# Scatters by pairs and paced weights in the expert stage, filler products on TensorE, and two pieces of work moved to GpSimd

## The chip, the core and the metric

One core of one Trainium2 chip runs the whole kernel as one program. The metric is the device time of one execution in microseconds (us). An execution that the hardware profiler recorded gives the rows that are read here. TensorE (PE) multiplies matrices, VectorE (DVE), ScalarE (ACT) and GpSimd (POOL) work on tiles, SyncE (SP) issues most of the transfers (DMAs); GpSimd issues the indirect ones, whose rows are picked by a list of indices. TensorE's clock stands at one of two levels, 1.2 or 2.4 GHz; the profile shows which was granted.

## What is computed

Two decoder layers on x of shape (8, 512, 256), 4096 tokens. Layer 0: attention, a correlation block against a context, and a routed mixture of 32 experts (4 per token) with shared experts. Layer 1: a linear recurrence, attention with 16 heads against the context, and a mixture of 64 experts (8 per token, at most 160 tokens each) with a shared one. The two parts that the change touches most, cut:

```python
R3, _ = jax.lax.scan(body, jnp.zeros_like(v), (W_topk, I_topk))   # correlation
return R @ Wout + bout
...
buf = jnp.zeros((NUM_EXPERTS, CAPACITY, H), x.dtype).at[se, rank].set(x[st], mode='drop')
h = jnp.einsum('ech,efh->ecf', buf, expert_w1)
x1, x2 = jnp.split(h, 2, axis=-1)
out = jnp.einsum('ecf,ehf->ech', x1 * jax.nn.silu(x2), expert_w2)
y = out[se, jnp.clip(rank, 0, CAPACITY - 1)]
y = jnp.where(valid[:, None], y * sw[:, None].astype(y.dtype), 0.0)
combined = jnp.zeros((T, H), x.dtype).at[st].add(y)
```

## The kernel before

The kernel is a row of stages, one after the other, each a block in which every engine has its own instruction list; engines wait for each other by semaphores, and a block ends when all its engines are done.

`mix_correlation` (from 265 us to 382 us of the profiled execution) normalises x on VectorE, correlates it with the context on TensorE, picks the best lags on VectorE while TensorE stands, reads a circulant matrix back through DRAM, multiplies with it (L572), copies the result into `z`, and computes for each of 8 batches an output row block (L583) plus the bias by a product with a row of ones (L584). VectorE adds five of the eight outputs to x and GpSimd three (`BY_POOL`); VectorE then takes the statistics of every tile (L658).

`mix_experts_routed` first ranks the tokens (to 579 us). GpSimd writes each token's row to its four places by 128 indirect scatters (L1686). At its end VectorE works out where each output will lie (`places_of_outputs`, L1891 and L1893, over tiles of 128x4224). Then 160 tiles go through the experts; VectorE copies each tile's weights (L2042).

`mix_heads` begins (842 us) with batches 0 and 1 of the recurrence, in the order of the list `BEFORE`: gathered rows are added, normalised, turned on TensorE (L1179), scanned on VectorE, and multiplied (L1186); between them lie the projections (L1100).

`mix_experts_sparse` ends the kernel (1856 us to 2567 us). Its 64 experts run in turn. For expert e TensorE makes six first products f=0..5 (L2619), each followed by ScalarE's silu (L2643) and VectorE's product (L2687), then the second product (L2626), and after each odd expert the tail rows of the pair (L2605; an expert has 128 rows and 32 tail rows). VectorE weighs the rows into `oa` at f=1 of the next expert (`weigh`, L2664) and the tails into `ob` at f=2 and 3 (`weigh_tails`). GpSimd adds them to the output in DRAM by indirect scatters (L2532), which must not overlap for different experts, since a token may be in several; it also gathers the rows of expert e+4 (L2133) and copies the indices (`take`, L2126). `oa` has two slots, freed by `rows_free`. SP loads the weights of expert e once the first products of expert e-2 are done (`after_first_product`): one transfer of 1536 KB for `w1` (two slots) and one of 768 KB for `w2` (four slots).

Of the kernel before, what the change touches and what calls it, by code (L numbers as in the profile page):

```python
# [16 lines left out]
P = 128  # L17
# [386 lines left out]
class CorrelationInputs:  # L404
# [4 lines left out]
    def __init__(self, nc, own, sems, ctx_in, w_q, b_q, w_out, b_out):  # L409
# [7 lines left out]
        self.bo = k.sb("bo", [1, D])  # L417
# [6 lines left out]
    def load(self, sp):  # L424
# [5 lines left out]
        sp.dma_start(self.bo[:], b_out.rearrange("(a n) -> a n", a=1)).then_inc(self.loaded, 16)  # L430
# [4 lines left out]
def mix_correlation(nc, ctx, x, ident, stats, mean, rstd, given, h_dram, c_dram, at_end):  # L435

    with ExitStack() as own:
# [37 lines left out]
        circ_ready, r_full, z_ready = s.sem("circ_ready"), s.sem("r_full"), s.sem("z_ready")  # L476
# [10 lines left out]
        with nc.Block() as block:  # L487
# [28 lines left out]
            def _(pe):  # L516
# [50 lines left out]

                pe.wait_ge(circ_ready, 1)
# [7 lines left out]
                pe.wait_ge(tp_free, len(USES))  # L576
                for b in range(B):
# [27 lines left out]
            def _(dve):  # L605
# [35 lines left out]

                dve.wait_ge(r_full, 1)
# [39 lines left out]
def mix_heads(nc, ctx, x, ident, ident_bf, stats, mean, rstd, ctx_in, mask_in, w_vT, w_kT, w_qT, w_oT, b_o, part_rows, mask_dram,  # L682
# [6 lines left out]
    with ExitStack() as own:  # L689
# [212 lines left out]
        with nc.Block() as block:  # L902
# [179 lines left out]
            def _(pe):  # L1082
# [499 lines left out]
def mix_experts_routed(nc, ctx, x, ident, stats, mean, rstd, w_gate, w_in, w_out, places, outputs, scattered, place_out, earlier):  # L1582
# [3 lines left out]
    with ExitStack() as own:  # L1586
# [12 lines left out]
        w2 = k.sb("w2", [P, E, D])  # L1599
        w_loaded = s.sem("w_loaded")  # L1600

        with ExitStack() as own2:
# [21 lines left out]
            place_f = k2.sb("place_f", [P, NT, TOP])  # L1624
            place = k2.sb("place", [P, NT, TOP], I32)
            bounds = k2.sb("bounds", [P, E + 1])
            shift = k2.sb("shift", [P, E + 1])
            shift_by = k2.sb("shift_by", [P, E + 1])
            reached = k2.sb("reached", [P, NT * TOP, E + 1])
            moved = k2.sb("moved", [P, NT * TOP])  # L1630
# [27 lines left out]
            with nc.Block() as block:  # L1658
                @block.sync
                def _(sp):  # L1660
                    sp.dma_start(wg[:], w_gate.rearrange("(c p) n -> p c n", p=P)).then_inc(wg_loaded, 16)
                    for n in range(NS):
                        sp.dma_start(sw1[:, n].rearrange("p c n -> p (c n)"), w_in[E + n]).then_inc(loaded, 16)
                        sp.dma_start(sw2[:, n, :], w_out[E + n]).then_inc(loaded, 16)
                    for n in range(0, E, 8):
# [3 lines left out]
                    earlier.clear(sp)  # L1669
# [121 lines left out]
                def _(dve):  # L1791
# [91 lines left out]
                    def places_of_outputs():  # L1883

                        flat, wide = place_f[:].rearrange("p t n -> p (t n)"), [P, NT * TOP, E + 1]
# [5 lines left out]
                        chain.link(nc.vector.tensor_tensor(reached[:], flat.unsqueeze(2).to_broadcast(wide),  # L1891
# [195 lines left out]
def mix_experts_sparse(nc, ctx, x, ident, stats, mean, rstd, w_gate, w_exp, sw_in, sw_out, rows, out):  # L2087

    with ExitStack() as own:  # L2090
# [420 lines left out]
        def quad(g):  # L2511
            return slice(g * TAIL, (g + 1) * TAIL)
# [303 lines left out]
```

## Time and profile before

| | before |
|---|---|
| median of 3 runs | 2580.38 us (2575.31 to 2581.76) |
| the profiled execution | 2569.09 us, span 2567.3 us |
| PE busy | 2188.0 us (85%) |
| DVE, POOL, ACT busy | 1349.8, 833.0, 786.2 us |
| mean granted clock | 0.937 of full speed |

The rows further down are of these kinds. A chain or timeline row gives its start in us, its length in us, the engine, the line and the operation (output <- inputs, how many); in square brackets stands how long the engine was idle before it and what ended that. A row of the list of waits gives who waited for whom: us in total, times, the longest. A row by line gives count and mean or median time. The median of the runs is 11 us above the profiled execution.

### The profile page before, as it was taken

How to read it: one execution, taken by the hardware profiler on the slowest of the kernel's cores; microseconds unless marked ns; L12 is line 12 of the kernel's file. 1: busy time of each engine (PE TensorE's matmuls, PEld its weight loads, DVE VectorE, ACT ScalarE, POOL GpSimd, SP SyncE). 2: the span in 40 equal slices, each digit the busy share in tenths (PEclk: the TensorE clock that was granted, in tenths of full speed). 3: DMA queues.
4: the chain of work that ended last, by engine and by line, in shares of the span. 5: the costliest groups of instructions: out<-in, count | busy, mean ns of one | idle time of the engine just before them, and what ended most of it. 6: DMA issues, size and time to landing. Idle time of an engine off the chain costs nothing. (4 is left out here: it accounts for less than half of the span.)

```text
span 2567.3 us, 39920 instructions
## 1 busy us (share of the span) xinstructions
PE 2188.0 (85%) x12118; PEld 1501.9 (58%) x12119; DVE 1349.8 (53%) x2976; ACT 786.2 (31%) x1695; POOL 833.0 (32%) x1016
## 2 busy tenths in 40 slices
PE   6999859819999466888888897999999999999996
PEld 3445536508999222433333334655588888888886
DVE  5553346536666567676777672589133333333332
ACT  2222303203333124565555664212111111111111
POOL 1100015770000546543451110222234444444444
PEclk9999959859999678998999998999999999999998
DMA  9996118325665535432442203200077777777774
GB/s 323 372 369 240 41 26 288 115 97 162 176 175 173 134 90 108 112 86 62 100 108 83 62 15 102 99 32 18 29 245 256 246 254 246 250 249 247 252 254 137
DMA packets 254146, 412.86 MB, mean 161 GB/s; under 512 B 29960, under 2 KB 224113, under 8 KB 245852
## 3 DMA queue, kind: packets, MB, share of 16 engines
q1 hardware_dynamic: 215388, 351.92, 40.5%
q0 software_dynamic: 38656, 59.70, 11.0%
q8 instruction: 50, 0.82, 0.1%
q14 instruction: 52, 0.43, 0.0%
HBM read 262.05 MB, written 148.89 MB: 160 GB/s over the span
## 5 line engine op out<-in xcount | busy, mean ns | idle before, releaser
L2619 PE MATMUL me_hp<-me_xgT,me_w 128*128 128x160 f32 x3072 | 442.2, 302 | 28.3 <-DVE me_hid L2687 27.7
L2619 PEld LDWEIGHTS me_hp<-me_xgT,me_w 128*128 128x128 f32 x3072 | 419.7, 190 | 58.2 <-DVE me_hid L2687 34.9
L1371 DVE TENSOR_REDUCE hd_nmax<-hd_wide 128x2 f32<-128x1024 f32 x256 | 307.5, 1219 | 128.1 <-PE hd_wide L1116 127.0
L1300 ACT ACTIVATE hd_prob<-hd_slim 128x512 f32<-128x512 f32 x512 | 276.2, 601 | 190.5 <-PE hd_slim L1127 190.1
L2643 ACT ACTIVATE me_act_out<-me_hp 128x160 f32<-128x160 f32 x384 | 116.8, 304 | 588.7 <-PE me_hp L2619 541.4
L2687 DVE TENSOR_TENSOR me_hid<-me_act_out,me_hp 128x160 f32<-128x160 f32 x384 | 121.6, 320 | 316.0 <-ACT me_act_out L2643 310.4
L1127 PE MATMUL hd_slim<-hd_q_stack,hd_k_stack 100*128 100x512 bf16 x512 | 200.0, 394 | 40.7 <-ACT hd_prob L1300 33.3
L1116 PE MATMUL hd_wide<-hd_k_stack,hd_q_stack 97*128 97x512 bf16 x512 | 201.2, 397 | 31.6 <-DVE hd_rest L1365 15.8
L2532 POOL DMA_INDIRECT out_x<-me_oa,me_then_a x64 | 101.6, 1588 | 251.9 <-DMA out_x<-me_ob,me_then_b 241.0
L2002 PEld LDWEIGHTS mr_e_hp<-mr_e_xtT,mr_e_w_now 128*128 128x128 f32 x1280 | 169.7, 193 | 8.4 <-ACT mr_e_xtT L2022 0.2
L2002 PE MATMUL mr_e_hp<-mr_e_xtT,mr_e_w_now 128*128 128x128 f32 x1280 | 170.5, 277 | 0.0
L2279 PE MATMUL me_r_hp<-me_r_xnT,me_r_sw 128*128 128x512 f32 x384 | 167.5, 592 | 0.0
L1127 PEld LDWEIGHTS hd_slim<-hd_q_stack,hd_k_stack 100*128 100x128 bf16 x512 | 50.2, 99 | 195.3 <-ACT hd_prob L1300 86.3
L999 POOL DMA_INDIRECT all_x<-outputs,rt_place x96 | 150.3, 1565 | 28.4 <-issue 28.4
L1686 POOL DMA_INDIRECT places<-mr_s_xg,mr_s_place x128 | 130.9, 1023 | 57.7 <-issue 38.7
L1139 PE MATMUL hd_pv<-hd_prob,hd_v 128*32 128x512 f32 x1024 | 137.8, 610 | 3.9 <-ACT hd_oT L1263 3.6
L2236 POOL TENSOR_TENSOR me_r_hid<-me_r_act_out,me_r_up_out 128x512 f32<-128x512 f32 x48 | 64.6, 1346 | 211.6 <-ACT me_r_up_out L2335 211.6
L2279 PEld LDWEIGHTS me_r_hp<-me_r_xnT,me_r_sw 128*128 128x128 f32 x384 | 72.3, 190 | 84.6 <-issue 84.2
L1988 PE MATMUL mr_e_xp<-all_ident,mr_e_xt 128*128 128x128 f32 x320 | 62.2, 277 | 57.7 <-DMA mr_e_xt<-places 57.7
L2057 DVE TENSOR_SCALAR mr_e_y<-mr_e_yp,mr_e_xt 128x256 f32<-128x256 f32 x160 | 77.2, 482 | 53.6 <-PE mr_e_yp L1994 48.4
L1116 PEld LDWEIGHTS hd_wide<-hd_k_stack,hd_q_stack 97*128 97x128 bf16 x512 | 50.3, 100 | 88.0 <-DVE hd_nmax L1371 28.1
L1994 PE MATMUL mr_e_yp<-mr_w,mr_e_hid 128*128 x320 | 97.8, 388 | 2.8 <-DVE mr_e_hid L2064 0.8
(382 smaller groups left out, 3559.9 us busy)
## 6 DMA issues: line engine op xcount, KB each, us to landing
me_w<-in_L_ffn_w_exp SPq DMA_DIRECT2D x64, 1536.0 KB, 7.1
places<-z_zero SPq DMA_DIRECT2D x64, 1152.0 KB, 11.8
me_w_first<-in_L_ffn_w_exp SPq DMA_DIRECT2D x32, 768.0 KB, 8.9
me_w_second<-in_L_ffn_w_exp SPq DMA_DIRECT2D x32, 768.0 KB, 9.0
mr_e_xt<-places SPq DMA_DIRECT2D x160, 144.0 KB, 2.3
outputs<-mr_e_y SPq DMA_DIRECT2D x160, 128.0 KB, 2.0
part_rows<-hd_parts SPq DMA_DIRECT2D x48, 256.0 KB, 2.4
hd_k_stack<-part_rows SPq DMA_DIRECT2D x192, 64.0 KB, 2.3
```

The costliest lines, as they stand in the source:

```text
L999: nc.gpsimd.indirect_dma_start(out=x[:, r * TB + j, :], out_offset=None, in_=outputs[:, :], in_offset=bass.IndirectOffsetOnAxis(ap=place[: ...
L1116: last = nc.tensor.matmul(wide[:, at, j, :], q_stack[0:FIRST_ROWS, bt.slot, h, qc * P:(qc + 1) * P], k_stack[0:FIRST_ROWS, bt.slot, h, :], ...
L1127: nc.tensor.matmul(slim[:, slim_slot(bt, item), :], k_stack[:, bt.slot, h, kc * P:(kc + 1) * P], q_stack[:, bt.slot, h, :], start=True, st ...
L1139: last = nc.tensor.matmul(pv[32 * j:32 * j + 32, :], v[:, slot, kc, head(g, j), :], prob[:, kc * GH + j, :], start=(kc == 0), stop=(kc == ...
L1300: nc.scalar.activation(prob[:, u, :], slim[:, slim_slot(bt, item), :], ACT.Exp, scale=D ** -0.5)\
L1371: nc.vector.tensor_reduce(nmax[:, g % 2, n // 2, c:c + 2], wide[:, at], AX.X, ALU.max, negate=True)\
L1686: nc.gpsimd.indirect_dma_start(out=places[:, :], out_offset=bass.IndirectOffsetOnAxis(ap=place[:, b * TB + j, n:n + 1], axis=0), in_=xg[:, ...
L2002: last = nc.tensor.matmul(hp[:, v, half * P:(half + 1) * P], w_now[:, (u - LAG_H) % W_SLOTS, c, half * F:(half + 1) * F], xtT[:, v, c, :], ...
L2279: last = nc.tensor.matmul(hp[:, u % 2, half, :], sw1[:, c, at:at + P], xnT[:, c, b * S:(b + 1) * S], start=(c == 0), stop=(c == DC - 1))
L2619: last = nc.tensor.matmul(hp[:, f % 3, half * CAP:(half + 1) * CAP], w1[:, sl, c, cols], xgT[:, sl, c, :], start=(c == 0), stop=(c == DC - 1))
L2643: nc.scalar.activation(act_out[:, f % 2, :], hp[:, f % 3, CAP:2 * CAP], ACT.Silu).then_inc(silu_done, 1)
L2687: nc.vector.tensor_tensor(hid[:, sl, f, :], act_out[:, f % 2, :], hp[:, f % 3, 0:CAP], ALU.mult).then_inc(h_free, 1)
```

## The change

In the last stage the scatters of two experts form a unit: GpSimd first issues the gathers for two later experts, waits until the pair before has landed, copies four indices, scatters rows and tails of the first expert, waits, and scatters those of the second. `oa` has four slots, and `pairs_landed` takes the place of `rows_free` and `tails_free`. The transfer of `w1` is cut into three of 512 KB, issued after the products 0, 2 and 4 of the first product of expert e-1 are counted, and `w2` after one more. In the correlation GpSimd adds the bias to all of x ahead of time, and L584 goes. TensorE gets filler products (`keep_warm`), whose results nobody reads, in the correlation and at the start of the heads. The work of `places_of_outputs` over 128x4224 goes from VectorE to 66 small operations of GpSimd beside the routed experts. SP clears the earlier phase's semaphores before it loads the routed weights, not after.

```diff
+                pool.wait_ge(given.loaded, 64)
+                pool.wait_ge(xn_ready, NT)
+                for b in range(B):
+                    xs = x[:, b * TB:(b + 1) * TB, :]
+                    nc.gpsimd.tensor_tensor(xs, xs, bo[:].unsqueeze(1).to_broadcast([P, TB, D]), ALU.add).then_inc(biased, 1)
+                pool.wait_ge(biased, B)
...
+                def keep_warm(n):
+                    for _ in range(n):
+                        nc.tensor.matmul(tp[:, 3, :], ident[:], wo[:].rearrange("p c n -> p (c n)"), start=True, stop=True)
+                pe.wait_ge(tp_free, len(USES))
+                keep_warm(9)
+                pe.wait_ge(weight_ready, 1)
+                keep_warm(8)
                 pe.wait_ge(circ_ready, 1)
...
-                        nc.tensor.matmul(o, z[:, c, b, :], wo[:, c, :], start=(c == 0), stop=False)
-                    nc.tensor.matmul(o, ones[0:1, :], bo[:], start=False, stop=True).then_inc(y_full, 1)
+                        last = nc.tensor.matmul(o, z[:, c, b, :], wo[:, c, :], start=(c == 0), stop=(c == DC - 1))
+                    last.then_inc(y_full, 1)
...
+                dve.wait_ge(biased, B)
                 dve.wait_ge(r_full, 1)
...
+                def keep_warm(n):
+                    for _ in range(n):
+                        nc.tensor.matmul(pv[:], ident[:], cT[:, 0, :], start=True, stop=True)
+                WARM = {("rtp", 0, 0): 11, ("prep", 0, 1): 4, ("rtp", 1, 0): 8}
...
                 for at, item in enumerate(BEFORE):
+                    keep_warm(WARM.get(item, 0))
...
+                    earlier.clear(sp)
                     for n in range(0, E, 8):
...
-                    earlier.clear(sp)
...
-                        chain.link(nc.vector.tensor_tensor(reached[:], flat.unsqueeze(2).to_broadcast(wide),
-                                                           bounds[:].unsqueeze(1).to_broadcast(wide), ALU.is_ge))
-                        chain.link(nc.vector.tensor_tensor(reached[:], reached[:], shift_by[:].unsqueeze(1).to_broadcast(wide), ALU.mult))
-                        chain.link(nc.vector.tensor_reduce(moved[:], reached[:], AX.X, ALU.add))
...
+                    chain.link(nc.gpsimd.tensor_scalar(moved[:], flat, shift_by[:, 0:1], None, ALU.add))
+                    for e in range(1, E + 1):
+                        chain.link(nc.gpsimd.tensor_scalar(step[:], flat, float(CAP * e), shift_by[:, e:e + 1], ALU.is_ge, ALU.mult))
+                        chain.link(nc.gpsimd.tensor_tensor(moved[:], moved[:], step[:], ALU.add))
+                    chain.link(nc.gpsimd.tensor_copy(place_out[:].rearrange("p t n -> p (t n)"), moved[:]))
...
-        oa = k.sb("oa", [P, 2, D])
+        oa = k.sb("oa", [P, GATHERED, D])
...
+                def in_pieces(e, place):
+                    for n, done in enumerate((FC, FC + 2, FC + 4)):
+                        sp.wait_ge(h_full, (e - 2) * FC + done)
+                        load_w1(sp, e, place, n)
+                    sp.wait_ge(h_full, (e - 2) * FC + FC + 5)
+                    load_w2(sp, e, place, w2[place])
...
+                def rows_again(e, place, count):
+                    pool.wait_ge(weighed, e + 3)
+                    pool.sem_inc(passed, 1)
+                    gather(pool, e + GATHERED, place, count)
...
+                    else:
+                        for a in range(2):
+                            count = count + 1
+                            rows_again(e + a, place + a, count)
+                        if k == 0:
+                            pool.wait_ge(xb_free, i + 1)
+                            count = count + 1
+                            gather_tails(pool, i + 1, count)
+                    if not (first and k == 0):
+                        pool.wait_ge(added, e * 32)
+                    pool.sem_inc(pairs_landed, 1)
+                    for a in range(2):
+                        for now, index in ((then_a, index_a), (then_b, tails)):
+                            count = count + 1
+                            take(pool, now[:, a, :], index[:, bass.ds(e + a, 1)], count)
+                    pool.wait_ge(weighed, e + 1 + 3)
+                    pool.sem_inc(passed, 1)
+                    pool.wait_ge(tails_out, i * 2 + k + 2)
+                    pool.sem_inc(passed, 1)
+                    for a in range(2):
+                        if a == 1:
+                            pool.wait_ge(added, e * 32 + 32)
+                            pool.sem_inc(passed, 1)
+                        scatter(oa[:, place + a, :], then_a[:, a, :])
+                        scatter(ob[quad(place + a), :], then_b[:, a, :])
...
-                    pe.wait_ge(w1_loaded[sl], t * 32 + 16 * (place // 2) + 16)
+                    pe.wait_ge(w1_loaded[sl], t * 96 + 48 * (place // 2) + 48)
...
-                    dve.wait_ge(rows_free, e + 1)
+                    dve.wait_ge(pairs_landed, pair + 1)
```

## Rows read from the trace of the kernel before

**Rows 1.** The page, chain that ended last: shares of the span by line.

```profile
DMA out_x<-me_ob,me_then_b 14%; POOL out_x L2532 2%; POOL me_xa L2133 1%; PE me_hp L2619 1%; DMA out_x<-me_oa,me_then_a 0%; POOL me_then_b L2126 0%; POOL me_now_a L2126 0%; POOL me_then_a L2126 0%; PE me_op L2626 0%; POOLq L2126 0%; POOLq L2127 0%; POOL me_now_b L2126 0%; POOLq L2128 0%; POOLq L2514 0%; PE me_tp L2605 0%
```

**Rows 2.** Waits from 1870 to 2530 us: us in total, times, longest.

```profile
DVE me_oa L2664 <- POOLq L2552: 75.1, 29, 3.5
```

**Rows 3.** Chain in order of time, one pair of experts: start, length, what.

```profile
2165.41 1.60 POOL out_x L2532
...
2169.76 0.16 POOL me_then_b L2126
...
2170.17 0.16 POOL me_then_b L2126
...
2171.29 4.97 DMA out_x<-me_ob,me_then_b
...
2178.93 7.36 DMA out_x<-me_ob,me_then_b
```

**Rows 4.** Timeline, the last pair's scatters, with no weights in flight.

```profile
2555.02 1.34 POOL L2532 DMA_INDIRECT out_x<-me_ob,me_then_b  x1 [0.91 <-POOL me_then_b L2126]
2558.79 1.55 POOL L2532 DMA_INDIRECT out_x<-me_oa,me_then_a  x1 [2.42 <-DMA out_x<-me_ob,me_then_b]
```

**Rows 5.** Timeline, first products of experts 1, 2, 3 and 63.

```profile
1865.91 6.78 PE L2619 MATMUL me_hp<-me_xgT,me_w 128*128 128x160 f32 x48
1876.87 6.79 PE L2619 MATMUL me_hp<-me_xgT,me_w 128*128 128x160 f32 x48
1886.32 6.78 PE L2619 MATMUL me_hp<-me_xgT,me_w 128*128 128x160 f32 x48
...
2539.11 6.73 PE L2619 MATMUL me_hp<-me_xgT,me_w 128*128 128x160 f32 x48
```

**Rows 6.** Timeline, ScalarE, silu of product f=3 of expert 2.

```profile
1881.59 0.30 ACT L2643 ACTIVATE me_act_out<-me_hp 128x160 f32<-128x160 f32 x1 [0.78 <-PE me_hp L2619]
```

**Rows 7.** DMA issues of the whole span: count, size, median us to landing.

```profile
me_w<-in_L_ffn_w_exp SPq DMA_DIRECT2D x64, 1536.0 KB, 7.1
...
me_w_first<-in_L_ffn_w_exp SPq DMA_DIRECT2D x32, 768.0 KB, 8.9
me_w_second<-in_L_ffn_w_exp SPq DMA_DIRECT2D x32, 768.0 KB, 9.0
...
out_x<-all_x SPq DMA_DIRECT2D x8, 512.0 KB, 2.9
```

**Rows 8.** Timeline and line view, end of the ranking; durations ns min/median/max.

```profile
525.13 4.56 DVE L1891 TENSOR_TENSOR mr_s_reached<-mr_s_place_f,mr_s_bounds 128x4224 f32<-128x4224 f32 x1
...
526.29 4.25 POOL L1686 DMA_INDIRECT places<-mr_s_xg,mr_s_place  x1 [0.31 <-issue]
...
L1686 POOL DMA_INDIRECT places<-mr_s_xg,mr_s_place x128: 965/969/4288, 402.4 to 571.1; - x128
```

**Rows 9.** Timeline, end of the correlation.

```profile
343.66 6.24 PE L572 MATMUL xa_misc<-xa_k_tok,xa_circ 128*128 128x128 f32 x32 [17.96 <-DVE xa_circ L640]
...
356.00 1.22 DVE L655 TENSOR_TENSOR all_x<-all_x,xa_tp 128x1024 f32<-128x1024 f32 x1 [3.31 <-PE xa_tp L584]
...
362.76 2.34 POOL L513 TENSOR_TENSOR all_x<-all_x,xa_y 128x1024 f32<-128x1024 f32 x1 [97.47 <-ACT xa_y L602]
...
380.31 1.40 DVE L658 BATCH_NORM_STATS2 all_stats<-all_x 128x6 f32<-128x256 f32 x4
```

**Rows 10.** Timeline, TensorE at the start of the heads.

```profile
874.98 1.94 PE L1179 MATMUL hd_wide<-all_ident,hd_xn 128*128 128x128 f32 x8 [13.22 <-DVE hd_xn L1458]
...
878.59 6.68 PE L1186 MATMUL hd_wide<-hd_wbc,hd_xT 128*128 128x256 f32 x16 [1.66 <-DVE hd_xT L1468]
...
893.98 3.75 PE L1100 MATMUL hd_wide<-hd_xT,hd_wq 128*128 128x512 f32 x4 [1.21 <-ACT hd_xT L1271]
...
941.45 1.98 PE L1100 MATMUL hd_wide<-hd_cT,hd_wk 128*128 128x512 f32 x4
```

**Rows 11.** VectorE beside GpSimd: weight copies by line, one normalisation in the timeline.

```profile
L2042 DVE COPY mr_e_w_now<-mr_w 128x512 f32 x161 | 67.0, 416 | 39.4 <-PEq L1658 38.8 <-issue 0.6
...
901.90 3.83 DVE L1458 TENSOR_SCALAR hd_xn<-all_x,all_mean,all_rstd 128x256 f32<-128x256 f32 x4
```

More of the change, by code:

```diff
@@ L1599, in mix_experts_routed @@
         w2 = k.sb("w2", [P, E, D])
+        place_f = k.sb("place_f", [P, NT, TOP])
+        bounds = k.sb("bounds", [P, E + 1])
+        shift = k.sb("shift", [P, E + 1])
+        shift_by = k.sb("shift_by", [P, E + 1])
         w_loaded = s.sem("w_loaded")
@@ L1940, in mix_experts_routed, with _ @@
             LOOPS = TILES // UNROLL
+            moved = k2.sb("moved", [P, NT * TOP])
+            step = k2.sb("step", [P, NT * TOP])
+            shifted = s.sem("shifted")
             with nc.Block() as block:
+                @block.gpsimd
+                def _(pool):
+                    chain = Chain(pool, shifted)
+                    flat = place_f[:].rearrange("p t n -> p (t n)")
+                    chain.link(nc.gpsimd.tensor_scalar(moved[:], flat, shift_by[:, 0:1], None, ALU.add))
[3 more added lines that the diff above has]
+                    chain.link(nc.gpsimd.tensor_copy(place_out[:].rearrange("p t n -> p (t n)"), moved[:]))
                 @block.sync
@@ L2213, in _ @@
                     for e in range(2):
-                        load_expert(sp, e, e, w2_first[:, e])
+                        for n in range(3):
+                            load_w1(sp, e, e, n)
+                        load_w2(sp, e, e, w2_first[:, e])
                     sp.wait_ge(gates_ready, 1)
@@ L2576, in _, with pair @@
-                pool.sem_inc(rows_free, 2)
-                pool.sem_inc(tails_free, 1)
+                def rows_again(e, place, count):
+                    pool.wait_ge(weighed, e + 3)
+                    pool.sem_inc(passed, 1)
+                    gather(pool, e + GATHERED, place, count)
+                def pair(i, k, first, last):
+                    e, place = i * GATHERED + 2 * k, 2 * k
+                    count = GATHERED + 1 + i * (3 * GATHERED + 1) + k * 7
+                    if last:
+                        count = GATHERED + 1 + i * (3 * GATHERED + 1) + k * 4
+                    else:
[23 more added lines that the diff above has]
+                        scatter(ob[quad(place + a), :], then_b[:, a, :])
@@ L2578, in _ @@
+                def turn(i, first, last):
+                    for k in range(2):
+                        pair(i, k, first, last)
+                pool.sem_inc(pairs_landed, 1)
                 pool.wait_ge(y_stored, 16 * B)
@@ L2658, in turned, with weigh @@
                                           xp[:, D:2 * D].rearrange("p (c n) -> p c n", c=DC)[:, :, quad(place)]).then_inc(xp_free, 1)
[L2660 removed]
+                def weigh(e, place, pair):
                     dve.wait_ge(o_full, e + 1)
[L2663 to L2664 removed]
+                    dve.wait_ge(pairs_landed, pair + 1)
+                    nc.vector.tensor_scalar(oa[:, place, :], op[:, place % 2, 0:D], xa[:, place, bass.ds(e + D, 1)], None, ALU.mult)\
                         .then_inc(weighed, 1)
@@ L2670, in weigh_tails @@
                         dve.wait_ge(tails_full, pair + 1)
-                        dve.wait_ge(tails_free, pair + 1)
+                        dve.wait_ge(pairs_landed, pair + 1)
                     else:
@@ L2688, in one @@
                         if f == 1 and not first:
-                            weigh(e - 1, (place - 1) % GATHERED)
+                            weigh(e - 1, (place - 1) % GATHERED, t * 2 + (place - 1) // 2)
                         if f in (2, 3) and sl == 0 and not first:
@@ L2702, in _ @@
                 experts_in_turn(dve, E, one)
-                weigh(E - 1, GATHERED - 1)
+                weigh(E - 1, GATHERED - 1, E // 2 - 1)
                 for odd in range(2):
```

75 lines of the change are left out of this document (14 added, 61 removed).

## The prediction

> **What bounds the kernel now.** I read first the chain of work that ended last. Its largest link is in the last stage, the 64 experts: the scatter of a pair's tail rows (`me_ob`) holds 14% of the span [rows 1]. The list of waits for that stage shows what it does to the compute engines: VectorE, about to weigh an expert's rows into `me_oa`, waited 29 times, 75.1 us in total, for GpSimd's sequencer to free the buffer [rows 2]. So GpSimd, with its scatters in series, sets the pace, and TensorE follows through VectorE.
>
> The chain cut to one pair of experts shows the series [rows 3]: first expert's rows issued at 2165.41, its tails at 2171.29 (landed 4.97 later), second expert's rows right behind and its tails at 2178.93 (landed 7.36 later, 2186.29), then the next pair. Where no weights are in flight, at the very end, tails are issued at 2555.02 and the next scatter can begin at 2558.79, some 0.8 after the landing, so a landing then takes about 3.0 [rows 4]. Weights cost each landing two to four microseconds.
>
> TensorE alone would be faster. Its first products begin at 1865.91, 1876.87 and 1886.32 before the queue of scatters has built up: a long expert (with the pair's tails) takes 10.96, a short one 9.45 [rows 5]. In every other pair the tail rows are turned as well, so I take 20.5 a pair. From expert 1 (1865.91) to expert 63 (2539.11) are 31 pairs in 673.2, 21.72 each [rows 5]. The difference, 1.22 x 31 = 37.8 us, is what the scatters cost there.
>
> **Last stage: scatters by pairs.** Now `oa` has four slots, and a pair's weighing asks only that the pair before the previous one has landed. GpSimd's series per pair becomes: four index copies, rows and tails of the first expert, one landing, rows and tails of the second, one landing. The copies are at most 0.41 apart (2169.76 to 2170.17) and the scatter follows the last by 1.12 [rows 3]: with 0.5 to notice the landing, 3.3. Rows to tails 1.9 (1.60 and a gap of 0.3), twice; 0.8 between the two groups. That is 3.3 + 1.9 + 0.8 + 1.9 = 7.9 plus two landings L. The gathers that stood between scatters now come ahead of the wait for the second landing and lie inside it. GpSimd keeps up with TensorE if 7.9 + 2L is at most 20.5, so L at most 6.3. The bounds of L are 3.0 [rows 4] and 7.36, measured for just such a group of rows and tails [rows 3].
>
> The paced weights decide it. Today one transfer of 1536 KB and one of 768 KB leave together and land after 7.1 and 9.0 [rows 7], so nearly any scatter finds a long transfer ahead of it; three pieces of 512 KB leave gaps and shorter rows between which a scatter gets its turn. I take L = 5, halfway between the ends; 7.9 + 10 = 17.9, and TensorE becomes the bound.
>
> What is late next is the last third of `w1`. SP waits for its product with all later pieces queued behind it, in the order in which they are needed. It is issued when product f=3 of the expert before is done; ScalarE takes that product 4.72 after the expert's start (1881.59 against 1876.87) [rows 5, 6], and the short expert leaves 9.45 - 4.7 = 4.75, the long one 6.2. A lone 512 KB transfer took 2.9; 768 KB behind 1536 KB cost 1.9 more, so 1.3 for each 512 KB that only streams; the whole 1536 KB took 7.1 [rows 7]. Bounds 2.9 and 7.1; I take 4, near the lone transfer since the piece before was sent two products earlier, and subtract 4 us for the times when a gather is in its way. Stage: 37.8 - 4 = **34 us less** (bounds 38 less, 58 more: rival 2).
>
> The Trainium skill speaks against smaller pieces: "DMA: Bandwidth & Descriptors", Bandwidth, wants at least 1 MiB per transfer and gives 0.95 us for 64 KB and 6.15 for 1 MB. An estimate from these figures puts 512 KB at 3.3 beside 2.1 for a third of 1536 KB; by that the sum would be some 19 us higher (rival 4). No row here shows a piece of this size beside scatters; the 2.9 of [rows 7] speaks for the faster end.
>
> **Packed places.** VectorE's two operations over 128x4224 elements (4.56 each, the first at 525.13) go away. VectorE was not late there: the stage ends with GpSimd's 128 scatters, the last at 571.1. But two of those scatters took 4.25 and 4.29 instead of 0.97, and the first of them, at 526.29, lies over that VectorE operation [rows 8]. GpSimd issues without a pause, so 2 x 3.3 = **6.6 us less**, on the path. Bounds 0 (if something else held them) and 7.
>
> Here the skill says something else: "SBUF — State Buffer", Who interferes with whom, infers that an operation of two tensors holds only the read side of the port shared with GpSimd, and that writing descriptors needs the other. By that the two slow scatters would have another cause and the 6.6 would stay (rival 5). The rows differ: 0.97 against 4.25 [rows 8]; I go by them.
>
> The 66 small GpSimd operations that take over run beside the first routed experts, some 30 us long (0.3 to 0.4 each, from 2.34 for 128x1024 [rows 9]). VectorE copies weights there, 0.42 a tile [rows 11], and beside GpSimd additions four normalisations took 3.83 [rows 11], so VectorE does lose time there. If 18 tiles each lose up to 0.3, that is 5 us; VectorE is not the bound of that stage, so **1 us more** (0 to 5). The cleared semaphores move ahead of SP's weight loads, which end well before 571: nothing; if that cover went, some microseconds.
>
> **Correlation bias.** GpSimd adds the bias in 8 additions of 2.34 = 18.7, starting when the last tile is normalised; it sat idle 97.47 before its first addition at 362.76 [rows 9], so they are hidden; without that cover they would cost up to 18.7. VectorE now waits for all eight ahead of its copies of `z`, with the outputs' additions queued behind that wait, but the eight are done by then. TensorE loses one product of three per batch. From VectorE's first addition (356.00) to the end (381.71) the stage took 25.7; VectorE's own work is 5 x 1.22 + 8 x 1.40 = 17.3 [rows 9]. With TensorE no longer ahead of it, 8.4 less, and 1 to 3 more because the first output comes sooner; GpSimd's share may hold VectorE 0 to 2. **10 us less** (6 to 13).
>
> **Products that keep the clock.** 17 of them fill the 17.96 that TensorE stood before the circulant products [rows 9]. In the heads, 11 take 11 of the 13.22 that TensorE stood before 874.98 [rows 10]. The sixteen records at 878.59 took 6.68 [rows 10]; at the higher level 3.5, so 3.1 less, and the same again for the second batch: 7 less with the transposes if the clock holds, nothing if not, 4 more if the extra products overrun. **5 us less**.
>
> **Sum**: -34 - 6.6 + 1 - 10 - 5 = -54.6. The profiled execution took 2569.1 (span 2567.3), which gives 2514.5 for such an execution; the median of the three runs shown is 2580.4, and against it the forecast is **2526**.
>
> **Rivals.** (1) *The scatters stay the bound.* If a landing keeps costing 6.9, GpSimd needs 7.9 + 13.8 = 21.7 a pair, as now, and the stage gains nothing: the other parts give -20.6, **2560**. For it: 7.36 in [rows 3]; against it: the pieces. (2) *Weights late, slower than before.* If a third of `w1` takes 7 us as the whole does, short experts stand 2.3 and long ones 0.8, 3.1 x 31 = 96, less 37.8: 58 more, and with the rest 2580 + 37 = **2617**. It decides from a landing of about 6.5 (1.8 + 0.3 a pair is 65 us, about all gains together). Against it: 2.9 alone. (3) *The clock isn't kept*, so that the change doesn't do what it says: the extra products cost what they bring, correlation gives 5, the heads lose 3: -34 - 6.6 + 1 - 5 + 3 = -41.6, **2539**. For it: TensorE still stands 2 to 4 us after them. (4) *Weights late in the short experts only.* A third pays the start of a transfer again, 3.3 (7.1 less three times 1.27) and 1.27, and 0.8 behind a gather: 5.4, so short experts stand 0.6, 31 times, 19 us: **2545**. For it: the 7.1 of [rows 7]; against it: the 2.9. (5) *The two slow scatters have another cause* and stay: **2533**; against it: they are the only two of 128 and lie where VectorE's two operations lie [rows 8].
>
> **How the numbers follow.** The forecast has 0.54, rival 1 0.18, rival 3 0.12, rival 2 0.07, rival 4 0.06, rival 5 0.03. Low end: all parts at their best, -38 - 7 - 13 - 7 = -65, 2515, less 5 for runs that differ by 0.2%: 2510. High end 2558 leaves out rival 2 and part of rival 1. About 0.3% (8 us) can be told from no change. Faster 0.89, same 0.04, slower 0.07.
>
> **What will show it.** Last stage right: VectorE's wait for the buffer gone, first products about 20.5 a pair apart, the chain of the stage on TensorE. Rival 1: GpSimd's scatters still in the chain, 21.7 a pair. Rival 2: TensorE waits for `w1`. Packed places: no scatter of `places` above 1.2. Correlation: 17 to 19 from VectorE's first addition to the last statistics. Clock: records at 878 in half the time. Wrong would be a landing above 6.3 or a third of `w1` above 4.75.

## The result and the profile after

The changed kernel took 2513.49 us (median of 8 runs, 2511.51 to 2520.02) against 2576.31 us of the kernel before beside it: ratio 0.9759, interval 0.9746 to 0.9773. The profiled executions went from 2569.09 to 2511.37 us, 57.7 less, where the terms of the prediction add to 54.6. The median lies 12.5 us under the forecast of 2526, inside the stated range of 2510 to 2558. By medians the change is worth 62.8 us; the 5 us between that and the profiled 57.7 stand in no stage below, as the profiled execution before (2569.09) was faster than each of the eight beside the changed kernel (2572.67 to 2581.76). The total hides two errors: a cause that was wrong, and a gain in a stage where a loss was expected.

The start times of six instructions cut a span into stages: GpSimd's first memset of the ranking (end of the correlation), the first transpose of the routed experts, the first memset and the first energies of the heads, the first product of the 64 experts, the end. The table gives the lengths in us, for all kernels of this study; the bold ones are those that the text turns on.

| kernel | correlation, from 0 | ranking | routed experts | heads' start | to last stage | last stage |
|---|---|---|---|---|---|---|
| before | 382.2 | 199.1 | 261.5 | 73.1 | 940.4 | 711.0 |
| after | 368.9 | 192.3 | 257.1 | 71.0 | 941.9 | 678.4 |
| whole_w1 | 368.5 | 192.5 | 257.2 | 70.9 | 942.6 | **677.3** |
| before_pieces | 384.8 | 199.3 | 261.6 | 73.2 | 942.6 | **712.7** |
| third_landing | 369.1 | 192.4 | 257.1 | 70.8 | 946.0 | **815.0** |
| places_dve | 371.4 | **199.3** | 261.0 | 73.6 | 946.0 | 680.0 |
| bias_pe | **379.3** | 193.0 | 260.8 | 70.9 | 942.7 | 679.0 |
| corr_cold | **372.6** | 193.6 | 256.4 | 73.2 | 942.8 | 680.4 |
| heads_cold | 370.2 | 192.7 | 257.0 | **71.3** | 941.7 | 678.8 |
| warmer | 370.1 | 192.7 | 257.2 | **68.4** | **946.3** | 675.8 |
| last_warm | 371.1 | 192.6 | 257.2 | 70.9 | 940.1 | 677.4 |
| shift3 | 369.0 | 192.3 | **260.9** | 73.2 | 942.6 | 679.5 |
| shift8 | 371.1 | 192.6 | **261.2** | 70.7 | 942.5 | 681.4 |
| plain | 369.4 | 192.3 | 257.1 | 71.2 | 940.2 | **674.8** |

Kernels that have the same program in a stage differ by up to 2.9 us in the correlation, 1.3 in the ranking, 2.9 at the heads' start, 4.3 on the way to the last stage and 3.0 in the last stage. Differences within that are not read as effects.

The page of the changed kernel has the chain on TensorE in place of the scatters [rows 1], and the pieces of `w1`:

```profile
PE 26%; DMA 1%; POOL 0%; issue 0%; DVE 0%; POOLq 0%; DVEq 0%; SPq 0%
...
me_w<-in_L_ffn_w_exp SPq DMA_DIRECT2D x192, 512.0 KB, 4.3
```

Its list of waits from 1860 to 2480 us has no row for VectorE and the buffer any more [rows 2]. Now GpSimd waits for VectorE, 84.9 us in 29 waits, so it has 2.9 us a pair to spare; TensorE's only wait for weights is 0.6 us:

```profile
POOL out_x L2572 <- DMA out_x<-me_ob,me_then_b: 100.8, 29, 5.1
POOL me_now_a L2159 <- DVE me_oa L2704: 84.9, 29, 5.1
...
PE me_hp L2659 <- DMA me_w<-in_L_ffn_w_exp: 0.6, 2, 0.4
```

The timeline of the changed kernel, in order: the end of the correlation (answers [rows 9]), TensorE at the heads ([rows 10]), then the last products of the last stage's preparation and first products of experts 0, 1, 2 and 63 ([rows 5]):

```profile
343.69 3.84 PE L587 MATMUL xa_misc<-xa_k_tok,xa_circ 128*128 128x128 f32 x32 [1.79 <-DVE xa_circ L654]
...
351.60 1.22 DVE L670 TENSOR_TENSOR all_x<-all_x,xa_tp 128x1024 f32<-128x1024 f32 x1 [1.22 <-PE xa_tp L597]
...
367.01 1.41 DVE L673 BATCH_NORM_STATS2 all_stats<-all_x 128x6 f32<-128x256 f32 x4
...
850.72 1.94 PE L1194 MATMUL hd_wide<-all_ident,hd_xn 128*128 128x128 f32 x8 [3.61 <-DVE hd_xn L1480]
854.32 5.23 PE L1201 MATMUL hd_wide<-hd_wbc,hd_xT 128*128 128x256 f32 x16 [1.66 <-DVE hd_xT L1490]
...
883.54 5.97 PE L1201 MATMUL hd_wide<-hd_wbc,hd_xT 128*128 128x256 f32 x16 [2.07 <-DVE hd_xT L1490]
...
1815.19 12.31 PE L2323 MATMUL me_r_yp<-me_r_sw,me_r_hid 128*128 128x256 f32 x48 [2.51 <-POOL me_r_hid L2271]
...
1831.18 9.65 PE L2659 MATMUL me_hp<-me_xgT,me_w 128*128 128x160 f32 x48 [0.65 <-DVE me_xgT L2697]
...
1843.61 6.78 PE L2659 MATMUL me_hp<-me_xgT,me_w 128*128 128x160 f32 x48
1854.57 6.79 PE L2659 MATMUL me_hp<-me_xgT,me_w 128*128 128x160 f32 x48
...
2481.85 6.73 PE L2659 MATMUL me_hp<-me_xgT,me_w 128*128 128x160 f32 x48
```

From expert 1 to expert 63 it is (2481.85 - 1843.61) / 31 = 20.59 us a pair, against 21.72 before. The circulant takes 3.84 instead of 6.24, and from VectorE's first addition to the end of the last statistics it is 16.8 us instead of 25.7. In the heads the clock is kept only in part: 5.23 and 5.97 for the sixteen records.

No scatter of `places` is slow any more (by line; ns min/median/max, against 4288 in [rows 8]):

```profile
L1706 POOL DMA_INDIRECT places<-mr_s_xg,mr_s_place x128: 965/969/1212, 389.0 to 551.1; - x128
```

### The profile page after: what moved, and what is told of

It reads as the page before. It is cut to its first block and busy times, and to the rows that moved or that the text cites. A ratio compares the mean times of both kernels' runs of the same rounds, so it can differ in the third digit from the quotient of the medians.

```text
span 2509.6 us, 40576 instructions
## 1 busy us (share of the span) xinstructions
PE 2194.5 (87%) x12182; PEld 1508.0 (60%) x12183; DVE 1337.8 (53%) x2971; ACT 786.2 (31%) x1695; POOL 884.5 (35%) x1090
## 5 line engine op out<-in xcount | busy, mean ns | idle before, releaser
L2659 PE MATMUL me_hp<-me_xgT,me_w 128*128 128x160 f32 x3072 | 437.0, 302 | 1.3 <-DVE me_xgT L2697 0.6
L1706 POOL DMA_INDIRECT places<-mr_s_xg,mr_s_place x128 | 124.3, 971 | 57.6 <-issue 38.7
L2083 DVE TENSOR_SCALAR mr_e_y<-mr_e_yp,mr_e_xt 128x256 f32<-128x256 f32 x160 | 77.2, 482 | 51.4 <-issue 25.8
```

Of the source, the lines that this page charges most:

```text
L1706: nc.gpsimd.indirect_dma_start(out=places[:, :], out_offset=bass.IndirectOffsetOnAxis(ap=place[:, b * TB + j, n:n + 1], axis=0), in_=xg[:, ...
L2659: last = nc.tensor.matmul(hp[:, f % 3, half * CAP:(half + 1) * CAP], w1[:, sl, c, cols], xgT[:, sl, c, :], start=(c == 0), stop=(c == DC - 1))
```

## Experiments

**The last stage: pieces or order?** First the changed kernel with each expert's weights sent as before.

```diff
-                    for n, done in enumerate((FC, FC + 2, FC + 4)):
-                        sp.wait_ge(h_full, (e - 2) * FC + done)
-                        load_w1(sp, e, place, n)
-                    sp.wait_ge(h_full, (e - 2) * FC + FC + 5)
+                    sp.wait_ge(h_full, (e - 2) * FC + FC)
+                    load_w1(sp, e, place)
                     load_w2(sp, e, place, w2[place])
```

> The changed kernel, with each expert's weights sent as before: w1 in one transfer of 1536 KB and w2 right behind it, both after the first product of the expert before. Theory A (the pieces shorten the landings, and two landings a pair then fit): landings go back to about 6.9 us, GpSimd needs 7.9 + 2 x 6.9 = 21.7 us a pair against 20.5 for TensorE, so the last stage loses 31 x 1.2 = 37 us: about 2550 us, GpSimd's scatters in the chain again. Theory B (the order by pairs alone brings the gain, because gathers now lie inside a landing and only two landings a pair are waited for): a pair stays at 20.5 to 20.8 us and the time at 2511 to 2518 us. Theory C (two transfers end earlier than four, so products stop waiting for weights): under 2511 us.

Ratio 0.9744 (0.9722 to 0.9766): as fast as the changed kernel. GpSimd waits longer for landings, but still also for VectorE (waits from 1860 to 2480 us, and the page's row of the transfer):

```profile
POOL out_x L2568 <- DMA out_x<-me_ob,me_then_b: 125.7, 29, 6.1
...
POOL me_now_a L2158 <- DVE me_oa L2700: 58.0, 29, 2.5
...
me_w<-in_L_ffn_w_exp SPq DMA_DIRECT2D x64, 1536.0 KB, 6.8
```

It has 58.0 / 29 = 2.0 us a pair to spare, and TensorE has no wait for weights at all. Theory A falls, theory B holds: the gain comes without the pieces.

The other way round, the kernel before with the pieces alone; the diff is in the main the one above, reversed.

> The kernel before, with one edit: w1 in three pieces of 512 KB after products f=0, 2 and 4 of the expert before and w2 behind f=5, the scatters in their old order. Theory A: landings fall from 4.97 and 7.36 to about 4.3, some 3.7 us less a pair where 1.2 is enough for TensorE to be the bound, so most of the 33 us come by this edit alone: 2543 to 2550 us. Theory B: the old order keeps three landings and two gathers in a row, so little comes of it: 2565 us or more. Theory C (a third of w1 is late behind rows that are scattered): slower than 2576 us.

Ratio 0.9976 (0.9961 to 0.9991). First products of experts 1 and 63, and the waits from 1880 to 2540 us:

```profile
1873.83 6.78 PE L2630 MATMUL me_hp<-me_xgT,me_w 128*128 128x160 f32 x48
...
2547.73 6.73 PE L2630 MATMUL me_hp<-me_xgT,me_w 128*128 128x160 f32 x48
```

```profile
DVE me_oa L2675 <- POOLq L2563: 30.9, 17, 9.0
PE me_hp L2630 <- DVE me_hid L2698: 15.2, 4, 7.3
PE me_hp L2630 <- DMA me_w<-in_L_ffn_w_exp: 6.7, 11, 1.2
```

That is (2547.73 - 1873.83) / 31 = 21.74 us a pair, as without pieces. VectorE's waits are fewer but up to 9.0 long, where the longest was 3.5, and TensorE waits for weights, which it did not before. GpSimd's waits for landings are as long in total as before, only elsewhere: 189.6 us for tails and 50.9 for rows, against 236.3 and 3.4 in a window of the same 660 us. Theory B holds. Why the stalls bunch was not settled.

So the order by pairs does it, and it changed three things: a landing less in each pair, all gathers moved behind the last scatter of a pair, and four slots in `oa`. GpSimd's waits in the kernel before (1870 to 2530 us) show that the landing that went, of the first expert's rows, was hardly waited for, since a gather and the index copies filled its time:

```profile
POOL out_x L2532 <- DMA out_x<-me_ob,me_then_b: 236.3, 58, 6.4
...
POOL me_then_b L2126 <- DMA out_x<-me_oa,me_then_a: 3.4, 7, 0.6
```

From rows to tails it was 5.9 us there (2165.41 to 2171.29 in [rows 3]), nearly all of it GpSimd's own work; it is 1.9 now. That work lies over the landing behind the pair's last tails instead, and the long waits for tails fall from two a pair (58) to one (29). So the landing and the gather went together. A third run starts from the kernel with `w1` whole, puts that landing back without the gather, and keeps the slots.

```diff
                         scatter(oa[:, place + a, :], then_a[:, a, :])
+                        if a == 0:
+                            pool.wait_ge(added, e * 32 + 16)
+                            pool.sem_inc(passed, 1)
                         scatter(ob[quad(place + a), :], then_b[:, a, :])
```

> The changed kernel with w1 in one transfer, and with one landing more in each pair: GpSimd waits until the rows of the pair's first expert have landed before it issues that expert's tails, so three landings a pair are in a row as before the change; the four slots of oa stay. With w1 in one transfer and two landings GpSimd waited 67.4 us in 30 pairs for VectorE, so it had 2.2 us a pair to spare at 20.58 us a pair. Theory A (the number of landings in a row sets the pace): a landing in place of the 1.9 between rows and tails is 2.4 to 3.3 us more, 20.8 to 21.7 us a pair, 31 times 0.2 to 1.1: 2518 to 2545 us, with GpSimd's scatters in the chain. Theory B (the four slots for VectorE bring it, so that a late scatter holds nobody up): 2511 us still. Theory C (landings get longer in this place, behind w1): over 2545 us.

Ratio 1.0284 (1.0264 to 1.0304): slower than before the change, theory A's mechanism with theory C's size. GpSimd's waits (1860 to 2600 us) and one pair of its timeline, with the first products of experts 1 and 63:

```profile
POOL out_x L2568 <- DMA out_x<-me_oa,me_then_a: 217.0, 29, 8.2
```

```profile
1847.52 6.78 PE L2658 MATMUL me_hp<-me_xgT,me_w 128*128 128x160 f32 x48
...
2167.91 1.63 POOL L2568 DMA_INDIRECT out_x<-me_oa,me_then_a  x1 [1.11 <-issue]
2177.05 1.35 POOL L2568 DMA_INDIRECT out_x<-me_ob,me_then_b  x1 [7.50 <-DMA out_x<-me_oa,me_then_a]
...
2611.88 6.73 PE L2658 MATMUL me_hp<-me_xgT,me_w 128*128 128x160 f32 x48
```

From rows to tails it is 9.1 us (2167.91 to 2177.05) where it was 1.9, and a pair takes 24.66 us. The four slots don't help against that: the landings in a row set the pace, and this one, with no work in it, costs more than twice what was expected (7.5 us of waiting on average, 217.0 / 29). No run moves the gathers alone, so how the gain divides between the landing and the gathers stays open.

**Packed places.** The changed kernel with `places_of_outputs` on VectorE again, and no GpSimd operations beside the experts.

```diff
+                        chain.link(nc.vector.tensor_tensor(reached[:], flat.unsqueeze(2).to_broadcast(wide),
+                                                           bounds[:].unsqueeze(1).to_broadcast(wide), ALU.is_ge))
+                        chain.link(nc.vector.tensor_tensor(reached[:], reached[:], shift_by[:].unsqueeze(1).to_broadcast(wide), ALU.mult))
...
-                        chain.link(nc.gpsimd.tensor_scalar(step[:], flat, float(CAP * e), shift_by[:, e:e + 1], ALU.is_ge, ALU.mult))
-                        chain.link(nc.gpsimd.tensor_tensor(moved[:], moved[:], step[:], ALU.add))
```

> The changed kernel with the packed places computed by VectorE ahead of the routed experts again (two operations over 128x4224 elements and a reduction), none by GpSimd beside them. Theory A: two of the 128 scatters of places take 4.25 us again instead of 1.0 and the stage ends 6.6 us later; if GpSimd's 64 small operations had cost the routed experts nothing, that is all: 2518 us. Theory B (the routed experts became 4.4 us shorter because something of this part moved): they go back to 261.5 us from their first transposes to the heads' first memset, about 2522 us. Theory C (the two scatters were slow for another reason): 2511 to 2513 us, no slow scatter.

Ratio 0.9804 (0.9783 to 0.9824). The two slow scatters are back, each over one of VectorE's two operations:

```profile
514.65 4.56 DVE L1912 TENSOR_TENSOR mr_s_reached<-mr_place_f,mr_bounds 128x4224 f32<-128x4224 f32 x1
...
515.80 4.25 POOL L1708 DMA_INDIRECT places<-mr_s_xg,mr_s_place  x1 [0.30 <-issue]
...
519.24 4.56 DVE L1914 TENSOR_TENSOR mr_s_reached<-mr_s_reached,mr_shift_by 128x4224 f32<-128x4224 f32 x1
...
520.35 4.29 POOL L1708 DMA_INDIRECT places<-mr_s_xg,mr_s_place  x1 [0.30 <-issue]
```

The ranking is 7.0 us longer, as theory A has it. The routed experts are 3.9 longer too, as theory B has it, but the run with the bias below shows the same without touching this part. The 2.5, 2.6 and 4.1 us in other stages lie in the bounds named above; no cause for them was shown.

**The correlation: bias and clock.** The bias by TensorE again, with the products that keep the clock:

```diff
-                        last = nc.tensor.matmul(o, z[:, c, b, :], wo[:, c, :], start=(c == 0), stop=(c == DC - 1))
-                    last.then_inc(y_full, 1)
+                        nc.tensor.matmul(o, z[:, c, b, :], wo[:, c, :], start=(c == 0), stop=False)
+                    nc.tensor.matmul(o, ones[0:1, :], bo[0:1, :], start=False, stop=True).then_inc(y_full, 1)
```

> The changed kernel with the correlation's output bias added by TensorE again (a third product per batch), none of GpSimd's eight additions ahead; the products that keep the clock stay. Theory A (TensorE's third product held up VectorE's additions): the correlation's end takes 3 to 8 us more, 2515 to 2520 us. Theory B (the higher clock alone brought the 13 us there): TensorE's outputs stay ahead of VectorE even with three products, no change within 2 us.

Ratio 0.9804 (0.9779 to 0.9828). The correlation ends 10.4 us later, more than theory A gave. The reverse, GpSimd's bias without the 17 products:

```diff
-                keep_warm(9)
-                pe.wait_ge(weight_ready, 1)
-                keep_warm(8)
```

> The changed kernel without the 17 products that keep the clock in the correlation; GpSimd's additions of the bias stay. Theory A (most of the 13 us there came from the missing third product, as the run with the product back says: 10.4): the circulant products take 6.2 us again instead of 3.8 and the correlation's end comes 2 to 4 us later. Theory B (the products that keep the clock overrun the gap, so they cost what they bring): no change there within 1 us. For the routed experts: if the turn of TensorE's loop costs by where its program lies (0.39 us a turn in four kernels, 0.14 to 0.24 in the changed one), this kernel, with 17 products fewer ahead of it, may be at either; that alone is 4 us. So 2513.5 to 2515.5 us with the fast turns, 2517 to 2519.5 with the slow ones.

Ratio 0.9796 (0.9781 to 0.9811). The correlation ends 3.7 us later, theory A; the circulant takes 6.39. The two edits together, 14.1, account for the 13.3 won, within the bounds named above. The windows of TensorE (stretch, length, busy time and records, granted clock, DMA share, GB/s) say why the bias weighs more. With the bias product:

```profile
344.00:351.00 7.00, 3.84 (x32) 1.00 0.01 2
351.00:356.00 5.00, 4.62 (x12) 0.72 0.00 0
356.00:361.00 5.00, 5.00 (x11) 0.50 0.00 2
361.00:366.00 5.00, 5.00 (x10) 0.50 0.00 0
```

Without it, in the run without the 17 products:

```profile
343.00:352.00 9.00, 6.39 (x32) 0.65 0.00 0
353.00:358.00 5.00, 4.87 (x16) 0.69 0.00 0
358.00:363.00 5.00, 3.10 (x15) 1.00 0.01 2
```

With the product of one row between the others TensorE falls from 1.00, the level that the 17 products had bought, to 0.50 and stays there; without it, it rises to 1.00 even from a low start. The changed kernel, which differs from the run with the bias product by the bias alone, has 1.00 from 350 to 360 us.

**The heads.** The changed kernel without its 23 products there (the call of `keep_warm` taken out), and one with 36 of them, and four at the end of the last stage's preparation:

> The changed kernel without the 23 products that keep the clock ahead of the heads. Theory A (they bring what the two profiles differ by there, 72.9 against 70.8 us): 2 us more, 2513.5 us. Theory B (VectorE's chain of normalising and scanning paces this stretch, TensorE's clock is worth nothing): 70.8 us still, 2511.5 us. Theory C (the whole 5 us of the prediction is in them, and the profile shown is an unlucky one): 75 to 76 us, 2516 us.

```diff
-                WARM = {("rtp", 0, 0): 11, ("prep", 0, 1): 4, ("rtp", 1, 0): 8}
+                WARM = {("rtp", 0, 0): 15, ("rout", 0, 0): 2, ("prep", 0, 1): 6, ("prep", 0, 3): 1, ("rtp", 1, 0): 10, ("rout", 1, 0): 2}
...
+                        if b == B - 1:
+                            for _ in range(2):
+                                nc.tensor.matmul(yp[:, 0, :], ident[:], xnT[:, 0, 0:S], start=True, stop=True)
                         pe.wait_ge(hid_ready, b * FC + FC + 2)
...
                     second(B - 1)
+                    for _ in range(2):
+                        nc.tensor.matmul(hp[:, 0, 0, :], ident[:], xnT[:, 0, 0:S], start=True, stop=True)
```

> The changed kernel with more products that keep the clock: ahead of the heads 15, 2, 6, 1, 10 and 2 (36 for 23), and four where TensorE stands 2.51 and 2.32 us at the end of the last stage's preparation, where its clock fell to half in the changed kernel (48 records at 12.31 us for 10.63, and the first expert 12.43 for 9.57). Theory A (each record at half clock is on the path): heads 4 to 6 us less, the end of the preparation and the first expert 4.5 less: 2501 to 2503 us. Theory B (VectorE paces the heads, the clock matters only in the last stage): 2506 to 2508 us. Theory C (extra products overrun their gaps): heads 1 to 3 us more, 2508 to 2511 us.

Without any: ratio 0.9768 (0.9750 to 0.9786), heads 71.3 against 71.0, theory B. With 36: 0.9759 (0.9743 to 0.9774). TensorE in the first, then in the second:

```profile
855.74 5.41 PE L1201 MATMUL hd_wide<-hd_wbc,hd_xT 128*128 128x256 f32 x16 [1.66 <-DVE hd_xT L1489]
...
885.41 5.92 PE L1201 MATMUL hd_wide<-hd_wbc,hd_xT 128*128 128x256 f32 x16 [1.66 <-DVE hd_xT L1489]
```

```profile
855.18 3.69 PE L1201 MATMUL hd_wide<-hd_wbc,hd_xT 128*128 128x256 f32 x16 [0.36 <-DVE hd_xT L1490]
...
884.86 3.69 PE L1201 MATMUL hd_wide<-hd_wbc,hd_xT 128*128 128x256 f32 x16 [0.36 <-DVE hd_xT L1490]
...
1834.70 6.79 PE L2664 MATMUL me_hp<-me_xgT,me_w 128*128 128x160 f32 x48 [0.65 <-DVE me_xgT L2702]
```

The 23 products buy 5.23 and 5.97 where none buy 5.41 and 5.92. The 36 do keep the clock, the heads are 2.6 us shorter and the last stage too (its first expert's products take 6.79 for 9.65), but the way in between is 4.4 longer, about what equal programs differ by. So the first expert's products come down as theory A has it, the heads by less than its 4 to 6, and no time is won that the ratio shows.

**The routed experts' 4.4 us.** The table has two lengths for this stage, 256.4 to 257.2 us and 260.8 to 261.6, and nothing between. TensorE's weight loads behind each turn of its loop of eight tiles show it, before and after:

```profile
PEld mr_e_yp L1994 <- issue: 7.4, 19, 1.0
```

```profile
PEld mr_e_yp L2020 <- issue: 1.9, 4, 1.0
```

The kernels with the short length share VectorE's program up to there, and no other does. So two kernels repeat a wait that VectorE already has, and nothing else (the line three times more; it becomes one instruction more, eight times four more):

```diff
                 dve.wait_ge(biased, B)
+                dve.wait_ge(biased, B)
+                dve.wait_ge(biased, B)
+                dve.wait_ge(biased, B)
```

> The changed kernel with a wait of VectorE in the correlation written three times more (for a semaphore that is long there), which puts one instruction more into VectorE's program ahead of the routed experts and changes no work. Theory A (the turn of VectorE's loop over the routed experts costs by where its program lies: in the five kernels whose VectorE has the changed kernel's program up to there the stage took 256.4 to 257.2 us, in the four where it has one instruction fewer or five more 260.8 to 261.6): the stage may go to about 261 us and the whole to 2515 us; if it does with one or with four instructions more, the place decides. Theory B (the additions by GpSimd and the packed places together make it shorter, not the place): 257 us and 2511 us with both.

> As the run before, with the wait written eight times more, which is four instructions in VectorE's program. Theory A: at either level, 257 or 261 us; the same level as the changed kernel in this one and in the run before would speak for theory B.

Ratios 0.9803 (0.9787 to 0.9820) and 0.9811 (0.9795 to 0.9828), routed experts 260.9 and 261.2 us, and the first of them has the row of the kernel before:

```profile
PEld mr_e_yp L2023 <- issue: 7.4, 19, 1.0
```

Theory B falls: idle instructions ahead of the loop, and no work, decide 4 us of this stage. That it is the place of VectorE's program in memory is inferred, and VectorE's own turn does not get slower: before `mr_e_y` it stands 25.8 us in 19 waits for nothing that the profile shows in the changed kernel, and 3.6 us in 3 in the kernel with the wait three times more, where TensorE is the late one. What in the turn costs the 4 us was not tried.

**What the parts are worth together.** The four products at the end of the preparation alone, then with `w1` whole and without the products in the heads:

> The changed kernel with four products more that keep TensorE's clock, two where it waits 2.51 us for the last hidden rows of the last stage's preparation and two behind its last products there; those ahead of the heads stay as they are. Theory A (half clock there cost 1.68 + 2.86 us, and nothing behind the last stage's start hangs on the phase): 4.5 us less, about 2507 to 2508 us. Theory B (what is won at one place is lost at another, as in the kernel with more products ahead of the heads): 2510 to 2512 us.

> The changed kernel with w1 in one transfer, without the 23 products ahead of the heads, and with the four products at the end of the last stage's preparation: what the runs so far showed to bring nothing is left out, what they showed to bring something is kept. Theory A (the parts add): preparation and first expert 4.5 us less, no waits for weights (0.6 to 1.8 less), the heads 0.5 more: 2506 to 2508 us. Theory B (what one place gains another loses): 2510 to 2513 us.

Ratios 0.9772 (0.9756 to 0.9789) and 0.9745 (0.9729 to 0.9762). The first took 2511.11 us, theory B: its first expert takes 9.57 again, but its last stage is only 1.0 shorter. The second is the fastest here by its median, 2508.65 us, with 674.8 in the last stage, between its two theories; its interval covers the changed kernel's ratio. It does with less what the change does.

## Why the prediction came out, and where it was wrong

**Last stage, -34, measured -32.6.** The bound was right: VectorE waited for scatters in series, TensorE alone needs 20.5 a pair (20.59 now). The step that failed is "The paced weights decide it". With `w1` whole GpSimd's own need is, by an estimate from its waits, 20.57 - 2.0 = 18.6 us, so 7.9 + 2L gives L = 5.3, not the 6.9 of rival 1, for which the 7.36 of the old order spoke. With pieces it is 20.59 - 2.9 = 17.7, L = 4.9, where I took 5. Both are under the 6.3 from which it decides, so pacing is worth 0.9 us a pair to an engine that has time to spare. The run with a third landing bears the 18.6 out: 7.2 more from rows to tails and 1.1 less of waiting for tails (91.1 / 28 for 125.7 / 29) make 24.7, measured 24.66. "DMA: Bandwidth & Descriptors", Bandwidth, in the Trainium skill wants large transfers: the rows agree in direction only, no wait of TensorE for whole transfers and 0.6 us for pieces, far from the 19 of rival 4. The 2.1 that the prediction sets there for a third of 1536 KB does not follow from the two figures of the Trainium skill: a straight line through them, an estimate, gives 8.9 for 1536 KB and so 3.0. A piece landed in 4.3 where I took 4, and my 4 us for late pieces were too many by 3.4. What was missing is the first expert: TensorE's clock fell in it (granted 0.77 from 1831 to 1844 us), 12.43 us (1831.18 to 1843.61) for 9.57, so the scatters brought some 35.5. The same fall cost 1.7 ahead of it, 12.31 for 10.63, about the 1.5 in "to last stage". Before, the same gap of 2.51 us had no fall behind it:

```profile
1842.12 10.63 PE L2288 MATMUL me_r_yp<-me_r_sw,me_r_hid 128*128 128x256 f32 x48 [2.51 <-POOL me_r_hid L2236]
...
1856.34 6.79 PE L2619 MATMUL me_hp<-me_xgT,me_w 128*128 128x160 f32 x48 [0.65 <-DVE me_xgT L2657]
```

**Packed places, -6.6, measured -6.6** from the first scatter to the last (168.7 to 162.1), by the cause named: the slow scatters come back with VectorE's operations. Rival 5 is out. "SBUF — State Buffer", Who interferes with whom, in the Trainium skill says that an operation of two tensors holds up GpSimd's reads, and infers that it leaves the descriptors' writing alone. The rows, 4.25 and 4.29 against 0.97 in two kernels, show that the issue of an indirect scatter is held up; whether in its reads or in its writing, no run here shows.

**GpSimd's operations beside the experts, +1, measured 0.** Three kernels that have them and the long turns took 260.8 to 261.2 us, three that have neither them nor the short turns 261.0 to 261.6. The 4.4 won there come with what stands ahead of VectorE's loop in its program, which no step of the prediction looked at.

**Correlation bias, -10, measured -10.4 by undoing it alone**; the stage gave 13.3. The 16.8 us from first addition to last statistics is VectorE's own work, as worked out (17.3), but the step "TensorE loses one product of three" is too small a reason: the product also held the clock at 0.50, so that a batch took TensorE 3.15 us (2.0 and 1.2 for its parts).

**Products that keep the clock, -5.** The sum has the wrong place for them. In the correlation they bring 3.7, for which I had allowed nothing; in the heads, where the 5 were to come from ("3.1 less, and the same again for the second batch"), they bring 0.3 of 71. The heads' 2.1 are not theirs: the kernel without them has 71.3, and three kernels with them have 73.2 to 73.6. VectorE's chain sets the times of all groups but the last, and the products end 2 to 4 us before TensorE is needed, after which the clock is low again: rival 3's reason, in one of the two stages.

So 54.6 stands beside 57.7 because errors cancel: 5.4 better in the routed experts (-4.4 for +1) and 3.3 in the correlation; worse by 2.9 in the heads, 1.4 in the last stage and 1.5 ahead of it. That the totals are so close is luck. The earlier clearing of the semaphores, put at nothing, was not run alone.

## What to carry to other kernels

Where transfers wait for one another in a row, count the landings that stand in a row, see which have other work lying over them, and take their price at the place where they will be issued: the order with one landing less in a pair was worth some 35 us, and a bare landing put back cost 138, while shorter transfers beside them, which I had thought decisive, brought nothing. Undo each part alone before crediting it: of six parts here two, the pieces and the products in the heads, bring nothing that can be measured. And a stage that differs by a fixed amount in kernels that do the same work there may owe it to what stands ahead of a loop, which one idle instruction shows.

## What the runs showed of the hardware that was not expected

- TensorE's clock stayed low beside products of one row. In the kernel before, TensorE is shown busy for 23 us without a gap, at a granted clock of 0.50 (a window of its trace):

```profile
355.00:378.00 23.00, 23.00 (x44) 0.50 0.00 0
```

With the one-row products gone and nothing else in their place it rose from 0.69 to 1.00 (the run without the 17 products, above). The Trainium skill, "TensorE: Matmul & The Clock Gate", What's actually happening, says that activity releases the throttle; these rows show an engine that the profile calls busy and that is not released.
- Equal gaps do not cost equally: 2.51 us of standing was followed by products at the higher clock before (10.63 us, granted 1.00 from 1842 to 1853 us) and partly at the lower after (12.31, granted 0.87 from 1815 to 1828).
- One idle instruction in VectorE's program made a loop of 160 tiles 3.8 us longer (257.1 to 260.9), in a kernel that otherwise does the same.
- A scatter's landing hangs on its place: beside whole transfers GpSimd waited 4.3 us on average for rows and tails issued together (125.7 / 29), and 7.5 for the rows alone (217.0 / 29). What makes the difference is open.
